# Second mixture of experts: result rows scattered into token order during the tile loop, final sums read as plain blocks

**Profiler page.** The page is one execution under the profiler, slowest core; times in us unless marked ns, Lnnn a source line. Parts: engine busy times, 40 slices in busy tenths (PEclk is TensorE's granted clock), DMA queues, the critical chain, the costliest instruction groups (busy, mean ns, idle before and its releaser), DMA issues.

```text
span 916.4 us, 10354 instructions
## 1 busy us (share of the span) xinstructions
PE 599.2 (65%) x3032; PEld 446.3 (49%) x3032; DVE 538.9 (59%) x1018; ACT 322.0 (35%) x536; POOL 465.7 (51%) x364
## 2 busy tenths in 40 slices
PE   1566878787878787761288888873867771656511
PEld 0445556565656565640265665652656661445300
DVE  3257878797969796962366566552564654444411
ACT  2435352525252525100154554551232320433400
POOL 0058988899989998996100000004575733000075
PEclk9967575758585858555599999986686875677755
DMA  9463526565556562600445455410010101445311
GB/s 359 145 151 80 144 58 150 167 146 171 142 163 151 168 145 68 151 0 23 153 129 160 151 159 171 147 45 15 12 30 23 30 15 33 128 129 138 100 33 37
DMA packets 67013, 101.22 MB, mean 110 GB/s; under 512 B 25742, under 2 KB 45198, under 8 KB 66958
## 3 DMA queue, kind: packets, MB, share of 16 engines
q1 hardware_dynamic: 62416, 93.07, 35.7%
q0 software_dynamic: 4096, 6.30, 2.6%
q10 hardware_dynamic: 446, 1.20, 0.4%
HBM read 37.67 MB, written 25.10 MB: 68 GB/s over the span
## 4 chain that ended last, share of the span: by engine, by line
PE 32%; DVE 19%; issue 18%; POOL 13%; ACT 9%; SPq 5%; DMA 4%; POOLq 0%; DVEq 0%; ACTq 0%
DVE sb_prod L1085 6%; POOL sb_yg L1382 5%; POOL xs L1363 5%; PE ps_pa L479 4%; PE ps_t L514 4%; PE ps_c L472 3%; PE ps_t L581 2%; PE ps_pb L599 2%; DVE sb_hats L1160 2%; DVE sb_hats L1071 2%; ACT sb_hats L859 2%; PE ps_t L582 1%; PE ps_t L590 1%; PE ps_t L589 1%; PE ps_c L499 1%
## 5 line engine op out<-in xcount | busy, mean ns | idle before, releaser
L1351 POOL TENSOR_TENSOR sb_acc<-sb_acc,sb_prod 128x1024 f32<-128x1024 f32 x128 | 300.2, 2376 | 12.0 <-DVE sb_prod L1085 11.7
L1382 POOL DMA_INDIRECT sb_yg<-ys,sb_jdx x64 | 61.4, 959 | 295.3 <-DMA ys<-sb_yt 277.3
L514 PE MATMUL ps_t<-sb_vbd,sb_hx 128*128 128x256 f32 x576 | 139.9, 391 | 69.9 <-DVE sb_prod L1085 57.8
L1085 DVE TENSOR_TENSOR sb_prod<-ps_t,sb_hy 128x1024 f32<-128x1024 f32 x128 | 153.6, 1216 | 41.7 <-PE ps_t L514 31.9
L514 PEld LDWEIGHTS ps_t<-sb_vbd,sb_hx 128*128 128x128 f32 x576 | 110.1, 267 | 100.2 <-DVE sb_prod L1085 70.1
L1363 POOL DMA_INDIRECT xs<-sb_xr,sb_idx x64 | 64.4, 1007 | 25.4 <-issue 15.8
L1213 DVE TENSOR_TENSOR sb_hid<-ps_t,sb_hid 114x512 f32<-114x512 f32 x69 | 46.4, 686 | 46.3 <-ACT sb_hid L880 41.0
L499 PE MATMUL ps_c<-sb_dwT,sb_omx 128*128 128x256 f32 x144 | 53.5, 527 | 14.8 <-DVE sb_hats L1071 10.2
L880 ACT ACTIVATE sb_hid<-ps_t 114x512 f32<-114x512 f32 x69 | 41.2, 599 | 48.0 <-PE ps_t L582 47.9
L499 PEld LDWEIGHTS ps_c<-sb_dwT,sb_omx 128*128 128x128 f32 x144 | 34.9, 259 | 23.3 <-issue 17.4
L479 PE MATMUL ps_pa<-sb_ypad,sb_diag 128*64 128x256 f32 x96 | 40.8, 599 | 8.2 <-ACT sb_yrep L781 8.2
(11 more groups left out here) (253 smaller groups left out, 1294.2 us busy)
## 6 DMA issues: line engine op xcount, KB each, us to landing
sb_hx<-sb_hats SPq DMA_DIRECT2D x384, 96.0 KB, 2.2
xs<-sb_x3t SPq DMA_DIRECT2D x32, 512.0 KB, 6.1
sb_acc<-in_wcat SPq DMA_DIRECT2D x16, 876.0 KB, 4.5
sb_yrep<-in_wcat SPq DMA_DIRECT2D x7, 876.0 KB, 4.5
sb_nt<-xs SPq DMA_DIRECT2D x32, 128.0 KB, 2.1
sb_acc<-in_ucat SPq DMA_DIRECT2D x22, 160.0 KB, 2.4
sb_xt<-xs SPq DMA_DIRECT2D x23, 128.0 KB, 2.2
ys<-sb_yt SPq DMA_DIRECT2D x16, 128.0 KB, 2.4
```

What stands on the lines that cost most here:

```text
L514: last = mm(tb[u % 2][:, j * 256:(j + 1) * 256], hx[q % 3][:, j, o:o + P], vbd[n % 2][:, j * 256:(j + 1) * 256], start=True, stop=True)
L1085: v.tensor_tensor(o.rearrange("p (g c q) -> p g c q", g=G, q=H), tb[u % 2][:, :].rearrange("p (g c q) -> p g c q", g=G, q=H), w, ALU.mult) ...
L1351: g.tensor_tensor(acc[n % 2][:, t, :], acc[n % 2][:, t, :], prod[a % 3][:, :], ALU.add).then_inc(s_pool_acc, 1)
L1382: g.indirect_dma_start(out=yg[b][:, t, z, :], out_offset=None, in_=ys[0:NJT[m] * TILE, :], in_offset=bass.IndirectOffsetOnAxis(ap=jdx[m][: ...
```

**Old kernel.**

| | us |
|---|---|
| median of the timed runs | 918.97 |
| profiled execution, whole | 918.25 |
| profiled execution, span of the core | 916.4 |
| busy: PE, DVE, POOL, ACT | 599.2, 538.9, 465.7, 322.0 |
| indirect scatters into `xs` on POOL | 64, of 1.007 us |
| indirect gathers from `ys` on POOL | 64, of 0.959 us |

**Reference program.**

```
x = x + L0_conv(layernorm(x))          # deformable 3x3 convolution
t = tokens(x)
t = t + L0_ffn(layernorm(t))           # 8 experts, top 2, hidden 682
x = x + L1_conv(layernorm(x))          # linear attention, 8 heads of 32
t = tokens(x)
t = t + L1_ffn(layernorm(t))           # 16 experts, top 2, hidden 128
x = from_tokens(t)
```

**Change tried.** The scatter goes to the other end of the tile loop. A third field is added to a row of `xs`: a row now has 129 floats (`ROW`), and the last is the number of the row in the result buffer to which this pair of token and expert belongs. With it:

- `norm` writes two versions of each row for the second mixture (first and second expert), 256 values in one instruction where it wrote 128. ScalarE writes the row numbers into them with one more small instruction in `slots`. The numbers come from the constants (`wide` grows from 1164 to 1260 columns).
- In the tile loop VectorE reads the row numbers of the loaded tile (`to`), replaced by rows in a spare region where the tile has padding. The result is no longer written by SP: POOL writes it with four indirect DMAs per iteration, 128 rows of 64 floats each (`nout`, L1410), straight into token order.
- The last sums read plain blocks: two ordinary DMAs per image from SP (`gather`, L439), for four images before the first sum, into `yg` and the free `xt` buffers.
- `jdx` for the second mixture goes, and with it five VectorE instructions of `route`.
- SP's wait before a load is now for VectorE's `nx` of three iterations before in place of TensorE's transposes. VectorE waits in `nx` and `nout` for scatters of POOL to have landed.
- Zeros are written in 16 DMAs of 1032 KB in pieces of 2064 bytes, where there were 32 of 512 KB in pieces of 4096 bytes. Rows of `xs` are 516 bytes for both mixtures.

The strings of `WEAVE` change for the second mixture:

```diff
@@ WEAVE, sp, the end @@
-        zzzzzzzzaa aaaapaaazz paaazzpaaa zzpaaazzpp ppaaaaaaxx xxxdxdxdxd xdxdxdxdxd xdxdxdxdxd xdxdxdxdxd xddddxxxxx dxxddxdxxx
-        ddxddxxddx dxxdddddhh hhhhhh
+        zzzzzzzzhh hhhhhhaaaa aapaaazzpa aazzpaaazz paaazzpppp aaaaaaxxxx xdxdxdxdxd xdxdxdxdxd xdxdxdxdxd xdxdxdxdxd dddxxxxxxx
+        xxxxxxxxxx hhhhhhhhhh hhhhhh
@@ streams @@
+    heads += [("gather", n, 1) for n in range(4)]
     for n in range(B):
-        heads += [("gather", n, 1), ("x4", n), ("store", n)]
+        heads += [("x4", n)] + ([("gather", n + 4, 1)] if n + 4 < B else []) + [("store", n)]
@@ sync: zeros @@
-                for h in range(2):
-                    rows = xs[(2 * g + h) * CAP // 2:(2 * g + h + 1) * CAP // 2, :]
-                    sp.dma_start(rows.rearrange("(p r) c -> p (r c)", p=P), zero[:, :]).then_inc(s_zero, 16)
+                w = CAP * ROW // P // 4
+                sp.dma_start(xs[g * CAP:(g + 1) * CAP, :].rearrange("(p r) c -> p (r c)", p=P).rearrange("p (a w) -> p a w", a=4),
+                             V(zero[:, :], [[0, 4], [1, w]])).then_inc(s_zero, 16)
@@ sync: nload @@
-                    sp.wait_ge(s_pe_mx, J0 + i - LB + 1)
+                    sp.wait_ge(s_dve_xl, J0 + i - LB + 1)
@@ sync: the result, the last reads @@
-            def nout(i):
-                sp.wait_ge(s_dve_nt, i + 1)
-                sp.dma_start(ys[2 * i * TILE:2 * (i + 1) * TILE, :].rearrange("(t p) c -> p t c", p=P),
-                             yt[i % 2][:, :, :, :].rearrange("p a t c -> p (a t) c")).then_inc(s_stn[i % 2], 16)
+            def gather(n, m):
+                if m == 0:
+                    return
+                b = n % 4
+                if n < 4:
+                    for c in range(2):
+                        sp.wait_ge(s_stn[c], 64 * (J1 // 4))
+                    if n < 2:
+                        sp.wait_ge(s_dve_x2, 2 * B)
+                else:
+                    sp.wait_ge(s_dve_x4, 2 * (n - 3))
+                for z in range(2):
+                    at = J1 * TILE + z * TOK + n * PIX
+                    sp.dma_start(zg[b][:, :, z, :], ys[1][at:at + PIX, :].rearrange("(t p) c -> p t c", p=P)).then_inc(s_gz[b], 16)
@@ scalar: slots @@
+                if m:
+                    af(xr[n % 4][:, :, :, 2 * C], rowid[:, at, :], ACT.Copy)
@@ vector: norm @@
-                        o, x = o.rearrange("p (d c) -> p d c", d=2), V(x, [[0, 2], [1, C]])
+                        o, x = V(o, [[ROW, j // 2 + 1], [C, 2], [1, C]]), V(x, [[0, j // 2 + 1], [0, 2], [1, C]])
@@ vector: nx, nout @@
+                if i >= 4:
+                    dve.wait_ge(s_stn[b], 64 * (i // 2 - 1))
+                v.tensor_tensor(to[i % 4][:, :].rearrange("p (a t) -> p a t", a=2), nt[i % LB][:, :, :, 2 * C],
+                                spare[:, 2 * TT * i:2 * TT * (i + 1)].rearrange("p (a t) -> p a t", a=2), ALU.max)
                 v.tensor_tensor(nl[b][:, :], ca[:, :], nh[b][:, :], ALU.subtract).then_inc(s_dve_xl, 1)
...
                 if i >= 2:
-                    dve.wait_ge(s_stn[b], 16 * (i // 2))
+                    dve.wait_ge(s_stn[b], 64 * (i // 2))
@@ gpsimd @@
+            def nout(i):
+                pool.wait_ge(s_dve_nt, i + 1)
+                for a in range(2):
+                    for t in range(TT):
+                        c = a * TT + t
+                        g.indirect_dma_start(out=ys[1], out_offset=bass.IndirectOffsetOnAxis(ap=to[i % 4][:, c:c + 1], axis=0),
+                                             in_=yt[i % 2][:, a, t, :], in_offset=None).then_inc(s_stn[i % 2], 16)
```

More of the change, by code:

```diff
@@ L30 @@
 NTRI = K // TRI
+ROW = 2 * C + 1
+TOK = NT * P
 RING = 4
@@ L146, in two @@
             return [sem(f"{name}{b}") for b in range(2)]
-        xs = nc.dram_tensor("xs", (E1 * CAP, 2 * C), f32).ap()
-        ys = nc.dram_tensor("ys", (J1 * TILE, C), f32).ap()
+        xs = nc.dram_tensor("xs", (E1 * CAP, ROW), f32).ap()
+        ys = [nc.dram_tensor(f"ys{m}", ((J0 * TILE, J1 * TILE + 2 * TOK)[m], C), f32).ap() for m in range(2)]
         def parts(tile, widths):
@@ L159, in build @@
         wide = sb("wide", [P, A["wide"].shape[1]])
-        (ident, eye2, upper, ones, negh, negb, mask2, iota, bmask, wo, bout, thr, jcon, ebase, tri0, tri1) = parts(
-            wide, (P, C, P, P, 1, 1, 2, 16, P, 2 * C, C, 8, 32, 16, E0 * E0, E1 * E1))
+        (ident, eye2, upper, ones, negh, negb, mask2, iota, bmask, wo, bout, thr, jcon, ebase, tri0, tri1, rowid, spare) = parts(
+            wide, (P, C, P, P, 1, 1, 2, 16, P, 2 * C, C, 8, 32, 16, E0 * E0, E1 * E1, 2 * NT, J1 * TT))
+        rowid = rowid.rearrange("p (t z) -> p t z", z=2)
         wo = wo.rearrange("p (c o) -> p c o", c=2)
@@ L210, in build @@
         xn2 = sb("xn2", [P, TT, C])
-        xr = [sb(f"xr{b}", [P, TT, 2 * C]) for b in range(4)]
+        xr = [sb(f"xr{b}", [P, TT, 2, ROW]) for b in range(4)]
         xf = [sb(f"xf{m}", [C + 1, PIX]) for m in range(2)]
@@ L227, in build @@
         idx = [sb(f"idx{m}", [P, NT, 2], u32) for m in range(2)]
-        jdx = [sb(f"jdx{m}", [P, NT, 2], u32) for m in range(2)]
-        shift = [sb(f"shift{m}", [P, NE[m]]) for m in range(2)]
-        rowf = [sb(f"rowf{m}", [P, NT * 2]) for m in range(2)]
+        jdx = sb("jdx", [P, NT, 2], u32)
+        shift = sb("shift", [P, E0])
+        rowf = sb("rowf", [P, NT * 2])
+        to = [sb(f"to{b}", [P, 2 * TT], u32) for b in range(4)]
         tilef = sb("tilef", [P, 1])
@@ L247, in build @@
         hid = [sb(f"hid{s}", [P, 2 * TILE]) for s in range(RING)]
-        xt = [sb(f"xt{b}", [P, TT, 2 * C]) for b in range(LB)]
+        xt = [sb(f"xt{b}", [P, TT, ROW]) for b in range(LB)]
         raw = [x[:, 0:WB] for x in (*(a[:, :, :].rearrange("p t c -> p (t c)") for a in acc), yrep)]
@@ L256, in build @@
         yg = [sb(f"yg{b}", [P, TT, 2, C]) for b in range(2)]
-        nt = [sb(f"nt{b}", [P, 2, TT, 2 * C]) for b in range(LB)]
+        zg = yg + [xt[b][:, :, 0:2 * C].rearrange("p t (z c) -> p t z c", z=2) for b in range(2)]
+        nt = [sb(f"nt{b}", [P, 2, TT, ROW]) for b in range(LB)]
         nh = [third[:, 1024 + b * 512:1024 + (b + 1) * 512] for b in range(2)]
@@ L326, in build @@
         s_dve_g, s_dve_rn, s_act_ix, s_dve_rt = two("s_dve_g"), two("s_dve_rn"), two("s_act_ix"), two("s_dve_rt")
-        s_gz = two("s_gz")
+        s_gz = [sem(f"s_gz{b}") for b in range(4)]
         s_dve_x4, s_pe_x4, s_act_o = map(sem, ("s_dve_x4", "s_pe_x4", "s_act_o"))
@@ L429, in store @@
                 sp.dma_start(out[n], outT[n % 2][:, :]).then_inc(s_out[n % 2], 16)
-            steps = {"zeros": zeros, "columns": columns, "x1": x1, "route": route, "load": load, "mout": mout, "nload": nload, "nout": nout, "store": store}
+            steps = {"zeros": zeros, "columns": columns, "x1": x1, "route": route, "load": load, "mout": mout, "nload": nload, "gather": gather, "store": store}
             walk("sp", steps)
@@ L977, in _ @@
             v.memset(tilef[:, :], float(TILE))
+            for b in range(4):
+                v.memset(xr[b][:, :, 0, 2 * C], 0.0)
             for m in range(2):
```

70 lines of the change are left out of this document (33 added, 37 removed).

**Effect.** Change in run time: -2.3%.

The changed kernel takes 899.34 us (median of 4 runs, 897.86 to 900.08), the kernel before 919.87 us (4 runs, 918.94 to 921.45). The ratio is 0.9772, with a 95% interval from 0.9755 to 0.9788: 20.5 us less. Predicted were 898.0 us. The profiled execution, the fastest of the four, took 897.86 us with a span of 896.0 us, against 918.25 and 916.4 before.

The account below looks back on a forecast made before the run. POOL's gathers alone were taken to bound the last 46 us, SP the tile loop. Start 796.4, scatters to 877.8, first read 880.3, plus 15.8 gives span 896.1; plus 1.85 beside it, 898.0 us, range 894 to 902 (chance 0.62).

Parts of the forecast that it names:

- first scatter starts: Tile loop: first result copied at 793.32 us, POOL could start at 793.6, small costs of 2.8 make it 796.4.
- from there to the last: Tile loop: POOL sets the pace, 15 x 5.1 + 3.87 us plus 1.0 us; last scatter starts at 877.8.
- last scatter to first read: After the loop: the last scatter lands after 2.3 us and SP issues its first read at about 880.3.
- first read to the end: Last sums: SP alternates two reads and a store, 1.5 us an image; 15.8 us in all, bounds 13 and 19.
- signs of being wrong: Loop scatter over 1.1 us or pairs over 5.6 apart; attention growing by much more or less than 2.5 us.
- 2.8 us of shift: Before the loop: ScalarE's extra instruction 1.7 us, wider norm 0.8, start 0.3; bounds 0.5 and 5.
- bubbles: Tile loop: gaps in POOL's row of scatters, 1.0 us in all, bounds 0 and 6.
- Rival 1: Tile loop: POOL's pace worse or VectorE-POOL waits leave gaps, 8 us more, 906 us; chance 0.19.
- Rival 2: Tile loop keeps its old 5.2 to 5.5 us pace, set by weights-to-result latency; 896 to 901 us; chance 0.04.
- slack: Tile loop: VectorE's result copy may begin 2.9 us before POOL needs it, takes 0.41, 2.5 us remain.
- Rival 3: Tile loop: VectorE's instructions block each scatter, 2.5 us per iteration, 40 us more, 938 us; chance 0.04.
- Costed at nothing: `route` cuts, SP's new wait, smaller zero pieces, 516-byte rows: 0 us; rows or zeros adding 5 to 10 us, chance 0.06.

Follow-up runs that it names:

- after_again: The changed kernel, unaltered, timed a second time on one chip beside the version whose stores ScalarE issues: 898.8 us.
- rows_only: The kernel before with only the change's work ahead of the loop (516-byte rows, double norm, zeros, SP's wait), old writes and gathers kept: 921.46 us, ratio 1.0022.
- half_scatter: The changed kernel with two scatters per tile-loop iteration in place of four, every second tile's results left out: 886.31 us, ratio 0.9638.
- yt4: The changed kernel with four result buffers in place of two, so VectorE's copy need not wait for scatters: 898.96 us, ratio 0.9784.
- tt_sbuf: The changed kernel with one more VectorE addition of 1024 values per loop iteration, both inputs in SBUF: 910.9 us, ratio 0.9895.
- tt_psum: The changed kernel with one more VectorE addition of 1024 values per loop iteration, one input in PSUM, one in SBUF: 901.27 us, ratio 0.9801.
- act_store: The changed kernel with four output buffers and stores issued by ScalarE instead of SP: 896.96 us; run again (act_store_again) 895.6 us.
- ring4: The changed kernel with four buffers for the output images in place of two, stores still issued by SP: 898.57 us, ratio 0.9767.
- copy_2port: The changed kernel with one more plain VectorE copy, SBUF to SBUF, per loop iteration ahead of the result copy: 904.47 us, ratio 0.982.

**Why the prediction was right, step by step.**

By its own sum, for the profiled execution:

| term | predicted | measured | after_again |
|---|---|---|---|
| first scatter starts | 796.4 | 793.98 | 797.16 |
| from there to the last | 81.4 | 81.31 | 80.47 |
| last scatter to first read | 2.5 | 2.19 | 2.19 |
| first read to the end | 15.8 | 18.5 | 18.7 |
| span | 896.1 | 896.0 | 898.6 |

**The mechanism was right**: the gathers are gone, the scatters lie beside the loop, POOL takes over the loop's pace, and the loop follows. That the span comes out within 0.1 us is luck: in this trace a start 2.4 us early cancels an end 2.7 us late, and in the second trace of the same kernel the start is 0.8 us late and the sum 2.5 us short. Two of the signs of being wrong that I had set did show: six scatters took over 1.1 us, and attention, from the first to the last scatter of its routing, grew by 0.4 us (108.8 to 109.3) and not by about 2.5.

**When it starts: 2.8 us of shift, of which the traces show other parts.** The first load goes out at 775.50 us, 0.16 later than before, and the first scatter starts 0.4 us after the 793.6 that would hold without any shift. One trace does not settle it, since its stretches move by more than that between executions: from the last scatter to the first gather of the first mixture, which the change hardly touches, it is 180.42 us before, 178.15 in this trace and 180.36 in after_again, whose first scatter starts at 797.16. The timed runs of rows_only say 1.9 us, and that interval holds the 2.8 too. By place: the start cost 0.95 us instead of 0.3 (POOL's first `rsqrt` at 16.39 instead of 15.44), as VectorE waited for a DMA of constants until 11.08 instead of 10.18. Attention grew from 145.21 to 146.19 us (first gather to the first scatter of the last image), 1.0 us where 2.5 were predicted, and by 0.2 and 0.1 us in rows_only and after_again. ScalarE's extra instruction takes 0.21 us, as expected, but POOL's waits for ScalarE grew only from 8.7 us to 9.4 over eight images. That it does not reach POOL 8 times in full is shown by this; why so little of it reaches POOL was not tried.

**The loop: right in sum, with other parts.** The spacing of undisturbed scatters is 0.958 + 0.305 = 1.263 us, 5.05 per iteration, where I took 5.1. There were no bubbles, where I took 1.0 us. In their place stand 1.75 us by which seven scatters were held. Rival 1 did not come: only the first scatter waited. Rival 2, a pace set by latency, is excluded by half_scatter. That the copy waits for the landing of scatters was read rightly from the code. Its slack was counted one scatter short: from the start of the last scatter of pair i-2 to the first of pair i are 1.26 + 5.05 = 6.3 us, and less the 2.2 of landing that leaves 4.1 us before POOL needs the copy, not 2.9 (in the trace the copy starts at 800.39 and its first scatter at 804.53). So the margin that I called small was larger, and yt4 gains nothing.

**Rival 3 was half real, and my reason against it was wrong.** I wrote that VectorE's work in the loop reads PSUM or has two inputs, and that therefore no instruction of it holds a scatter. The splittings (L1183) have two inputs in SBUF and do. The steady rows of attention did not show it: they said that VectorE seldom does such work there at a scatter's start. The trace of the kernel before did have it, outside the stretch of the earlier trace rows (600 to 780 us). Over the whole kernel the line reaches 1.258 us, and at the start of four scatters of 1.24 to 1.26 us, in the convolution, an instruction with all its inputs in SBUF was under way. The line, and one of the four:

```profile
L1363 POOL DMA_INDIRECT xs<-sb_xr,sb_idx x64: 955/964/1258, 167.0 to 771.7; - x64
```

```profile
216.27 1.26 POOL L1363 DMA_INDIRECT xs<-sb_xr,sb_idx  x1 [0.30 <-issue]
215.41 1.28 DVE L1046 SCALAR_TENSOR_TENSOR sb_vbd<-sb_vh,sb_wide,sb_vm 128x1024 fp32r<-128x1024 f32 x1
```

The price was far lower than in the rival, because the hold ends with the one instruction under way: 1.75 us in 16 iterations instead of 40. tt_sbuf shows how near it can come: 12 us of the 20 were lost with one instruction of 1.2 us more per iteration. The Trainium skill (SBUF — State Buffer, "SBUF: two separate sides") names the copy in a two-port mode and, in its list, also VectorE instructions with two inputs in SBUF, against POOL's work that reads SBUF; I had weighed only the first. By that rule, the traces agree: 20 and 23 long scatters against 3. It also says that whichever is first has the ports for its whole instruction. Where the scatter is first, the traces agree only in part. All 13 splittings in the loop of the changed kernel took 0.69 us, also those that began 0.15 us or more into a scatter and ran beside it. But in the second trace of this kernel, and in four others (tt_psum, yt4, act_store, act_store_again), a splitting that began less than 0.04 us before a scatter was the one held, up to 0.76 us long, and the scatter was not:

```profile
839.61 0.96 POOL L1410 DMA_INDIRECT ys<-sb_yt,sb_to  x1 [0.30 <-issue]
839.60 0.74 DVE L1183 TENSOR_TENSOR sb_hats<-sb_yrep,sb_hats 64x512 fp32r<-64x512 f32 x1
```

**Costed at nothing: it held.** The zeros go at 372 GB/s from 20 to 25 us instead of 420, last until about 32 us, and nothing waits there. SP's new wait for `nx` did not slow the loads before POOL did.

**The end: 15.8 us were 18.5, and this is the step that failed.** I had SP alternate two reads and a store in 1.5 us and gave the last image the 4.5 us of before; I forgot what ScalarE's copy waits for, the landing of the store of two images before from the same one of two `outT`. The last read was out 11.2 us after the first had started instead of 9.5, of which 1.0 us is the one long issue at 884.28 and the rest issues of more than 0.5 us. The last image took 5.5 us from 890.47, when its data were there, to the end, instead of 4.5: TensorE was done with it at 892.16, and the copy started at 893.17, when `outT` came free. In after_again the reads took 10.4 us, and the last copy waited for `outT` longer, 2.35 us. act_store has neither stores in SP's order nor waits for `outT` and comes to 17.1 and 17.3 us behind the last scatter; that is near what my sum had for that stretch (2.5 + 15.8 = 18.3). How much of its gain is the buffers and how much the order is not settled, since the trace of ring4 has a long issue.

**What to carry to other kernels.**

Indirect DMAs cost their issuing engine about 1.26 us apiece wherever they stand, so 64 of them beside a loop in which the engine idles can beat 32 behind it; ask then whether the loop's pace (here 4.5 us) stays below theirs (5.05). When an end is cut, follow each queue through it for everything that its entries wait for: here a store waits for a copy, and the copy for a buffer that an earlier store still holds. When a row says that an effect is absent, look at the same line over the whole trace before leaving it out. Two terms of a sum that are wrong in opposite ways look like a good forecast, so check the terms.

**What was not expected of the hardware.**

An indirect scatter on POOL is lengthened when, at its start, VectorE is in the midst of an instruction with two inputs in SBUF (0.69 us or 1.22 us long) or of a plain copy from SBUF to SBUF (0.69 us). It then takes 0.83 us from the end of VectorE's instruction on: 801.56 + 1.40 - 802.13 = 0.83, 846.70 + 1.40 - 847.27 = 0.83, 831.69 + 1.76 - 832.62 = 0.83. Undisturbed, it takes 0.96. This holds within 0.03 us for all long scatters of the changed kernel, tt_sbuf and tt_psum, and for 20 of the 23 of copy_2port; the other three are the ones with a copy that began after them. With an input in PSUM, at the same length and place in the tile loop, it stays at 0.96. So it does beside a sum over rows (TENSOR_REDUCE), whose only input lies in SBUF, in the trace of the kernel before:

```profile
421.01 0.96 POOL L1363 DMA_INDIRECT xs<-sb_xr,sb_idx  x1 [0.30 <-issue]
419.54 2.35 DVE L1093 TENSOR_REDUCE sb_dsum<-sb_acc 128x64 f32<-128x1024 f32 x2 [5.60 <-POOL sb_acc L1351]
```

A splitting that began 0.1 us or more after a scatter did not lengthen it, and a copy that began 0.3 us after it did. Not explained by this is the very first scatter of the kernel: it took 1.20 us in the trace before and 1.18 in the changed kernel's, beside an instruction with an input in PSUM. Whether the scatter is held at reading its indices or at writing descriptors, these runs don't tell.
